# Scalings ahead of transposes made as products with diagonal matrices in a gated int8 layer and mixture-of-experts kernel

**Profiler page.** One profiled execution on the slowest core, in us unless ns is written; L12 is line 12 of the kernel. 1 busy time (PEld: TensorE's weight loads), 2 busy tenths in 40 slices (PEclk: granted clock), 3 DMA queues, 4 the chain that ended last, 5 costly groups with the idle time before them and its releaser, 6 DMA issues.

```text
span 106.4 us, 2184 instructions
## 1 busy us (share of the span) xinstructions
PE 94.4 (89%) x729; PEld 80.2 (75%) x729; DVE 83.6 (79%) x244; ACT 71.7 (67%) x158; POOL 58.5 (55%) x102
## 2 busy tenths in 40 slices
PE   0996879998787999999999999999999999999940
PEld 0334457977645977889879998999989999899930
DVE  1499999999894799999668499999959659397510
ACT  5003999999899899935635919997839658395000
POOL 6063679898988589968777401461705206051141
PEclk9999999999999999999999999999999999999998
DMA  1889498969991683410387899999999801001011
GB/s 8 282 261 368 149 366 302 338 202 399 324 331 38 184 306 108 165 35 6 99 292 293 252 346 389 366 361 332 329 421 356 294 7 42 8 0 55 0 49 49
DMA packets 14602, 22.66 MB, mean 213 GB/s; under 512 B 1287, under 2 KB 13063, under 8 KB 13568
## 3 DMA queue, kind: packets, MB, share of 16 engines
q1 hardware_dynamic: 13824, 20.46, 56.1%
q0 software_dynamic: 768, 2.07, 5.4%
HBM read 20.46 MB, written 2.10 MB: 212 GB/s over the span
## 4 chain that ended last, share of the span: by engine, by line
PE 52%; DVE 31%; issue 4%; POOL 4%; DMA 3%; POOLq 1%; ACT 1%; DVEq 0%
PE bk L1430 27%; PE bk L1441 13%; PE bk L1443 6%; DVE am L806 4%; DMA x<-in_x 3%; DVE x L887 3%; DVE st L730 3%; DVE am L753 2%; DVE am L759 2%; PE bk L1377 2%; POOL sc L382 2%; PE bk L1414 2%; DVE am L866 1%; POOLq L39 1%; DVE prio L902 1%
## 5 line engine op out<-in xcount | busy, mean ns | idle before, releaser
L499 POOL DMA_INDIRECT out<-xrow,sidx x8 | 13.4, 1676 | 30.7 <-DVE xrow L1053 23.0
L1430 PE MATMUL bk<-rows_w,w_sb 128*128 128x128 f32 x192 | 23.1, 276 | 0.1
L1430 PEld LDWEIGHTS bk<-rows_w,w_sb 128*128 128x128 f32 x192 | 22.2, 192 | 0.4 <-DVE rows_w L993 0.2
L1441 PE MATMUL bk<-w2p,hh 128*128 128x512 f32 x56 | 20.8, 410 | 0.3
L1443 PE MATMUL bk<-w2p,hl 128*128 128x256 f32 x56 | 15.7, 281 | 0.0
L591 ACT ACTIVATE w2p<-w_sb 128x1024 fp32r<-128x1024 f32 x12 | 12.3, 1053 | 5.0 <-PE bk L1443 5.0
L1041 DVE TENSOR_TENSOR hl<-bk,hh 128x512 fp32r<-128x512 f32 x16 | 10.8, 687 | 5.4 <-ACT hh L612 5.4
L1032 DVE TENSOR_TENSOR w2p<-w_sb,w2p 128x1024 fp32r<-128x1024 f32 (+1 forms) x13 | 14.4, 1136 | 0.3
L1441 PEld LDWEIGHTS bk<-w2p,hh 128*128 128x128 f32 x56 | 10.6, 188 | 2.8 <-issue 0.6
L605 ACT ACTIVATE bk<-bk 128x512 f32<-128x512 f32 x16 | 9.4, 586 | 3.6 <-PE bk L1430 3.6
L1248 PE MATMUL bk<-identb,upper 128*128 128x512 bf16 x29 | 9.1, 456 | 2.7 <-POOL upper L312 2.7
(11 more groups left out here) (177 smaller groups left out, 225.3 us busy)
## 6 DMA issues: line engine op xcount, KB each, us to landing
w_sb<-in_w SPq DMA_DIRECT2D x12, 1024.0 KB, 6.8
x<-in_x SPq DMA_DIRECT2D x4, 256.0 KB, 4.1
cw<-in_ctx_gu SPq DMA_DIRECT2D x4, 256.0 KB, 4.9
cw<-in_w SPq DMA_DIRECT2D x1, 1024.0 KB, 5.5
out<-x SPq DMA_DIRECT2D x4, 256.0 KB, 2.5
x<-in_w SPq DMA_DIRECT2D x1, 1024.0 KB, 5.6
wide_a<-in_w SPq DMA_DIRECT2D x1, 1024.0 KB, 5.2
wide_b<-in_w SPq DMA_DIRECT2D x1, 1024.0 KB, 8.3
```

Source lines behind the costliest of these rows:

```text
L499: nc.gpsimd.indirect_dma_start(out_rows, bass.IndirectOffsetOnAxis(ap=sidx[:, e:e + 1], axis=0), yo[:, e % 2, :], None, bounds_check=last_ ...
L1430: ins = nc.tensor.matmul(HB[e % 2][:, m, n * C:(n + 1) * C], wv[:, k, f:f + P], xgT[:, e % B, k], start=(k == 0), stop=(k == K - 1))
L1441: nc.tensor.matmul(YB[e % 2], hh[:, e % 2, n], w2p[:, e % 2, n].rearrange("p a d -> p (a d)"), start=(n == 0), stop=False)
```

**Old kernel.**

| what | value |
|---|---|
| time, median of 3 runs | 108.38 us (108.36 to 108.96) |
| the profiled execution: time, span | 108.19 us, 106.4 us |
| TensorE busy | 94.4 us (89%) |
| VectorE busy | 83.6 us (79%) |
| ScalarE busy | 71.7 us (67%) |
| GpSimd busy | 58.5 us (55%) |
| mean granted TensorE clock | 0.995 |

**Reference program.**

```python
# x: [4, 256, 256], ctx_gu: [4, 256, 256], ctx_d: [4, 256, 128], E = 8 experts, F = 1024
def smooth_quant_linear(x, w):                 # x: [T, D], w: [O, D]
    amax_x, amax_w = max|x| over rows, max|w| over rows
    s  = sqrt(max(amax_x, EPS) / max(amax_w, EPS))        # one scale for each of the D columns
    xs, ws = x / s, w * s
    x_scale = max(max|xs| over D, EPS) / 127              # one for each row
    w_scale = max(max|ws| over D, EPS) / 127
    x_q, w_q = round(xs / x_scale), round(ws / w_scale)
    return x_q @ w_q.T * x_scale * w_scale.T

h = smooth_quant_linear(layernorm(x), ctx_gu)             # layer 1
gate, up = split(h)
x = x + tanh(g_xattn) * smooth_quant_linear(silu(gate) * up, ctx_d)   # layer 2
# then: top-1 routing with capacity 128, gelu experts (w1, w2), added to x with tanh(g_ffn)
x = x + tanh(g_ffn) * moe(layernorm(x), w_gate, w1, w2)
```

**Change tried.**

`diag1` and `diag2` are square matrices with the scales on the diagonal. In layer 1 the weights are no longer scaled on ScalarE and then transposed: ScalarE scales the identity (128x128 in place of 128x256), and TensorE multiplies the unscaled weights with that diagonal, which transposes and scales them in one product. The activations of layer 1 are treated as before. In layer 2 `scale2` of ScalarE goes away; VectorE makes both diagonals (`diagonal2`), and `turn4` multiplies the unscaled activations and weights with them. The orders of all engines are changed too; some of the `fill` products go, and the two halves of the last expert's second product change places.

```diff
+        diag1 = wide_a[:, :, K * T:K * T + K * P].rearrange("p b (k i) -> p b k i", k=K)
-        aw = wide_b[:, :, 0:2 * T].rearrange("p b (c t) -> p b c t", c=2)
+        diag2 = wide_b[:, :, 0:2 * P].rearrange("p b (c i) -> p b c i", c=2)
...
             # ScalarE, scale1(b, a)
-                    last = nc.scalar.activation(xs1[:, b, c], (bk[b][:, 0, k * T:(k + 1) * T], cw[:, b, k])[a],
-                                                ACT.Identity, scale=sc1[:, b, c:c + 1])
+                    if a == 0:
+                        last = nc.scalar.activation(xs1[:, b, c], bk[b][:, 0, k * T:(k + 1) * T],
+                                                    ACT.Identity, scale=sc1[:, b, c:c + 1])
+                    else:
+                        last = nc.scalar.activation(diag1[:, b, k], ident[:], ACT.Identity, scale=sc1[:, b, c:c + 1])
...
-            def scale2(b):
-                act.wait_ge(scale2_ready, b + 1)
-                nc.scalar.activation(aw[:, b, 0], a_sb[:, b], ACT.Identity, scale=sc3[:, b, 0:1])
-                nc.scalar.activation(aw[:, b, 1], dw[:, b], ACT.Identity,
-                                     scale=sc3[:, b, 1:2]).then_inc(scaled2, 1)
...
             # ScalarE, order after silu(2)
-            scale2(0)
             move1(3)
-            move_row1(3)
-            scale2(1)
+            tanh_gates()
+            quantise2(0)
             silu(3)
-            quantise2(0)
-            scale2(2)
-            tanh_gates()
+            split_high(0, 0)
             quantise2(1)
-            scale2(3)
             move2(0)
+            quantise2(2)
             move2(1)
-            quantise2(2)
             quantise2(3)
...
             # VectorE
+            def diagonal2(b):
+                dve.wait_ge(scale2_ready, b + 1)
+                if b == 0:
+                    dve.wait_ge(consts, 3)
+                for a in range(2):
+                    last = nc.vector.tensor_scalar(diag2[:, b, a], ident[:], sc3[:, b, a:a + 1], None, ALU.mult)
+                last.then_inc(diag2_ready, 1)
...
             # TensorE, turn2(b, a)
-                        ins = nc.tensor.transpose(bk[b][:, a, j * D + k * P:j * D + (k + 1) * P],
-                                                  xs1[:, b, a * K + k, j * P:(j + 1) * P], ident[:])
+                        dst = bk[b][:, a, j * D + k * P:j * D + (k + 1) * P]
+                        if a == 0:
+                            ins = nc.tensor.transpose(dst, xs1[:, b, k, j * P:(j + 1) * P], ident[:])
+                        else:
+                            ins = nc.tensor.matmul(dst, cw[:, b, k, j * P:(j + 1) * P], diag1[:, b, k], start=True,
+                                                   stop=True)
...
             # TensorE, turn4(b)
-                pe.wait_ge(scaled2, b + 1)
+                pe.wait_ge(diag2_ready, b + 1)
...
-                        ins = nc.tensor.transpose(bk[b][:, 0, c * I:(c + 1) * I], aw[:, b, a, j * P:(j + 1) * P],
-                                                  ident[:])
+                        ins = nc.tensor.matmul(bk[b][:, 0, c * I:(c + 1) * I],
+                                               (a_sb, dw)[a][:, b, j * P:(j + 1) * P], diag2[:, b, a],
+                                               start=True, stop=True)
...
             # TensorE, order
             product1(3)
-            fill(0, 1, 2)
             turn4(1)
-            fill(1, 1, 4)
+            turn4(2)
             turn5(0)
-            fill(2, 1, 1)
-            turn4(2)
+            turn4(3)
             turn5(1)
-            turn4(3)
...
+            last_out_high()
             last_out_low()
-            last_out_high()
```

More of the change, by code:

```diff
@@ L210, in gated_smoothquant_moe_kernel @@
         ratio2_ready, scale2_ready = sem("ratio2_ready"), sem("scale2_ready")
-        scaled2, t4_ready, q2s_ready, recip2_ready = sem("scaled2"), sem("t4_ready"), sem("q2s_ready"), sem("recip2_ready")
+        diag2_ready, t4_ready, q2s_ready, recip2_ready = sem("diag2_ready"), sem("t4_ready"), sem("q2s_ready"), sem("recip2_ready")
         scales_out_ready = sem("scales_out_ready")
@@ L272, in _ @@
                 load_w2(e)
-            sp.wait_ge(scaled1[1], B)
+            sp.wait_ge(t2_ready[1], B)
             load_w2(3)
@@ L434, in _ @@
             root1(1)
+            rstd1(3)
             root1(2)
-            rstd1(3)
             shift1(3)
@@ L440, in _ @@
             round1(0, 1)
+            round1(0, 0)
             gate_w(1)
-            round1(0, 0)
+            gate_w(2)
             root1(3)
@@ L445, in _ @@
             more_consts()
-            gate_w(2)
             round1(1, 1)
+            gate_w(3)
             round1(2, 1)
@@ L450, in _ @@
             act_product(0)
-            gate_w(3)
             round1(3, 1)
             root2(0)
+            act_product(1)
             round1(3, 0)
-            act_product(1)
             act_product(2)
             root2(1)
+            row_part(0)
             root2(2)
-            row_part(0)
-            row_part(1)
+            scales_out(0)
             act_product(3)
@@ L463, in _ @@
             root2(3)
+            scales_out(1)
+            row_part(1)
             round2(1)
-            scales_out(0)
-            scales_out(1)
+            round2(2)
             row_part(2)
-            row_part(3)
             scales_out(2)
-            round2(2)
             scales_out(3)
             round2(3)
+            row_part(3)
             rstd2(0)
@@ L479, in _ @@
             rstd2(2)
+            rstd2(3)
             norm2(2, 0)
-            rstd2(3)
             norm2(3, 0)
@@ L506, in _ @@
             act.wait_ge(dve_consts, 1)
+            act.wait_ge(consts, 3)
             nc.scalar.activation(unused[:], mhalf[:, 0:1], ACT.Silu)
@@ L645, in _ @@
             quantise1(2, 0)
+            silu(0)
+            move1(1)
+            quantise1(3, 1)
             move_row1(1)
-            silu(0)
-            quantise1(3, 1)
-            move1(1)
             move1(2)
-            quantise1(3, 0)
             move_row1(2)
             silu(1)
+            quantise1(3, 0)
             silu(2)
-            scale2(0)
+            move_row1(3)
             move1(3)
-            move_row1(3)
-            scale2(1)
+            tanh_gates()
+            quantise2(0)
             silu(3)
-            quantise2(0)
-            scale2(2)
-            tanh_gates()
+            split_high(0, 0)
             quantise2(1)
-            scale2(3)
             move2(0)
+            quantise2(2)
             move2(1)
-            quantise2(2)
             quantise2(3)
@@ L670, in _ @@
             move2(2)
+            move2(3)
             square2(1)
-            move2(3)
-            split_high(0, 0)
             square2(2)
             square2(3)
-            gelu_table()
+            split_high(0, 1)
             first_turned()
-            split_high(0, 1)
             gelu(0, 0)
             hidden_high(0, 0)
+            half_logits()
             gelu(0, 1)
             hidden_high(0, 1)
+            split_high(1, 0)
             turned(1)
-            half_logits()
-            split_high(1, 0)
+            split_high(1, 1)
             turned(2)
-            split_high(1, 1)
             gelu(1, 0)
             hidden_high(1, 0)
+            gelu_table()
             gelu(1, 1)
+            turned(3)
             hidden_high(1, 1)
-            turned(3)
             for e in range(2, E):
@@ L1072, in _ @@
             aggr(1)
+            norm1(0)
             var(1)
-            norm1(0)
             amax_w(0)
@@ L1077, in _ @@
             guard_w(0)
+            amax_w(1)
             aggr(2)
-            amax_x(0)
+            guard_w(1)
             recip_w(0)
             var(2)
+            amax_x(0)
+            recip_w(1)
             floor_w(0)
             product_w(0)
-            amax_w(1)
+            amax_x(1)
             ratio1(0)
-            guard_w(1)
+            floor_w(1)
+            product_w(1)
+            bn(3)
+            ratio1(1)
             amax_w(2)
-            recip_w(1)
-            amax_x(1)
-            floor_w(1)
+            aggr(3)
             guard_w(2)
-            product_w(1)
+            var(3)
             recip_w(2)
-            ratio1(1)
-            bn(3)
             amax_x(2)
@@ L1098, in _ @@
             product_w(2)
+            mean_eps(0)
             ratio1(2)
-            aggr(3)
+            amax2(0, 1)
+            mean_eps(1)
+            guard2(0, 1)
+            amax_w(3)
+            recip2(0, 1)
+            amax2(1, 0)
+            amax2(0, 0)
+            guard2(1, 0)
             centre_w()
[L1102 to L1105, removed]
             guard2(0, 0)
-            recip2(0, 1)
-            mean_eps(2)
-            amax2(1, 0)
+            guard_w(3)
             recip2(0, 0)
-            amax_w(3)
-            guard2(1, 0)
-            guard_w(3)
             amax2(1, 1)
+            recip_w(3)
             recip2(1, 0)
```

(123 more changed lines are left out.)

**After the run.** The kernel now needs 2.4% more time.

The changed kernel took 110.94 us (median of 4 runs, 110.83 to 111.38) against 108.38 us (median of 4 runs, 108.36 to 108.96): 1.0238 times the time before, with an interval of 1.0196 to 1.028. It is 2.4% slower. A run more than 1.5% above the fastest of its own kernel counts as slow, and only the other runs are compared. The profiled execution took 110.83 us, with a span of 108.7 us and a mean granted clock of 0.998.

The account below looks back on a forecast made before the run. The prediction took a nearly full ScalarE to bound the first 48 us, with VectorE as full up to 31 us. Its terms, -1.7 - 0.3 + 0.5 = -1.5 us, gave 106.9 us, range 105.4 to 108.5 us.

Parts of the forecast that it names:

- the order among the experts: Behind the first expert's product: the experts' new order may close 0.3 us of TensorE's waits.
- ScalarE as the limit of the layers: First 48 us: ScalarE, nine tenths or more busy in most slices, sheds work; about 1.7 us less to first expert's product.
- The 3.7 us that leave ScalarE: Second layer: its scalings, about 0.93 us a batch, leave ScalarE, 3.7 us for four batches.
- the two later batches' scalings: Second layer: 1.9 us among the quantisings that end the layer, counted as about 1.7 us less.
- The row that was read as a wait for ScalarE's scaling: Near 34 us, second layer: VectorE's row maxima stood 1.42 us until TensorE turned a tile ScalarE had scaled just before.
- TensorE's products: Products with the diagonals: 0.24 us each, four of them under 1 us, little more than the transposes.
- VectorE's diagonals: Second layer: two 128x128 scalings a batch added to VectorE, 0.45 us for the pair, 1.8 us in all.
- The end: End of the kernel: two additions follow TensorE in place of one, 0.5 us more.
- The path to slower that the prediction named: Around 30 us: without fill products TensorE idles, its clock falls from 2.4 to 1.2 GHz, 110 us; slower had chance 0.09.

**Why the prediction was wrong.**

**The main cause.** The changed kernel is slower by 2.4% mainly because VectorE's new order puts the softmax behind the line that waits for the gathered rows of the fourth expert (`expert_in(3)`). VectorE stood there for 2.51 us, the softmax ended at 60.4 us, and TensorE's product with it (`slot_gates`) stood for 1.40 us. With that single line put back the kernel took 109.13 us in place of 110.94 us (ratios 1.007 and 1.0238, 1.8 us); the same line swapped in the kernel before made that one slower by 1.8 us (110.51 us, ratio 1.0162). The other 0.5 us is the end of the kernel, told last in this section.

**The step that failed with the largest price: the order among the experts.** The prediction gave it a gain of 0.3 us, with no row for it. The stretch from the first expert's product to the last addition that follows TensorE at once took 1.64 us more (56.03 us in place of 54.39 us). TensorE's own order does fill its gaps earlier: the first turn of gathered rows moved ahead of two of the products, and with the softmax put back the stretch took 54.17 us, 0.22 us less than before. What VectorE waits for is not in the prediction. VectorE took its functions in the order of its list: the softmax had its input from ScalarE at 51.50 us, and VectorE stood idle from 54.55 us, but the softmax began at 57.48 us, behind the line that stood for the rows. When `slot_gates` was moved behind TensorE's next product, so that it no longer stood in front of work that was ready, the time did not fall (110.58 and 111.44 us): TensorE stood 1.67 us for VectorE one step later. Why the rows land when they do is only read, not tested: the gather shown in the chain began at 52.21 us and landed 4.82 us later, and in that time the share of busy DMA engines was 0.83, with a 1 MB load of weights, issued at 51.86 us, under way for 4.8 us. The Trainium skill, Trainium Kernel Development and Optimization, section Key Constraints, says that DMAs issued from SP, ACT and POOL queues all run on the same 16 DMA engines and interleave; the trace agrees in so far as that load from SP and the gather from POOL overlap from 52.21 us to near 56.7 us.

**The step that failed with the forecast gain: ScalarE as the limit of the layers.** The 3.7 us that leave ScalarE were right (25.27 to 21.59 us busy between 20 and 48 us), but none of it came back: the first expert began 0.15 us later, in place of 1.7 us earlier. A busy share of nine tenths was taken for the limit. VectorE had nearly the same share (24.89 of 28 us), and the chain of waits of the kernel before goes through it: from 20 us to the first expert's product its pieces add up to 16.9 us on VectorE and 0.9 us on ScalarE. Those 0.9 us are the second batch's scalings (29.32 to 30.23 us); the two later batches' scalings, from which the 1.7 us were to come, are not on it.

The row that was read as a wait for ScalarE's scaling, VectorE's row maxima standing still for 1.42 us until 34.11 us, was not one. The maxima waited for the third batch's tile, and these lines of the kernel before show its two scalings and its turn:

```profile
31.60 0.52 ACT L558 ACTIVATE wide_b<-wide_a,sc 128x256 f32<-128x256 f32 x1
32.00 0.52 ACT L559 ACTIVATE wide_b<-dw,sc 128x256 f32<-128x256 f32 x1
...
33.48 0.60 PE L1325 MATMUL bk<-ident,wide_b 128*128 128x128 f32 x4
```

ScalarE was done at 32.52 us, 0.96 us before TensorE turned the tile; TensorE had other functions ahead of it in its order (`turn5(0)`, which itself stood 0.41 us for GpSimd, and a fill product). The scalings that the prediction put "just before", at 33.51 and 33.92 us, are the last batch's; they ended at 34.44 us, and their tile was turned at 35.16 us.

With the diagonals alone, and every other order as before, the kernel took 110.94 us (ratio 1.0236): ScalarE stood 3.2 us for VectorE's `gate_up`, which had VectorE's own diagonals in front of it. With the first layer's diagonals alone it took 108.17 us (ratio 0.9994). So the second layer's diagonals cost time in those places of VectorE's order, and the new orders of the first 48 us, with the fill products that went, took that back, up to the 0.15 us. Which of them did that was not tried.

**A term that was mis-sized: TensorE's products.** For the last batch VectorE's diagonals took 0.50 us where ScalarE's scalings took 0.93 us, close to the forecast (0.45 and 0.93 us). The four products that follow took 1.16 us (from 34.22 to 35.38 us; the trace has two records for each product and one for each transpose), and the four transposes that they replace 0.63 us in the kernel before:

```profile
35.16 0.63 PE L1325 MATMUL bk<-ident,wide_b 128*128 128x128 f32 x4
```

The prediction had them "under 1 us, little more than the transposes". The 0.5 us more on TensorE use up the 0.43 us that the scaling saves: the two steps add up to 1.66 us in place of 1.56 us. The last batch's row maxima did begin 0.43 us earlier than before (35.41 and 35.84 us), as its turn had moved ahead of `turn5(1)` in TensorE's order; but the addition of the layer's result to `x` then stood 0.68 us for TensorE and began at 37.20 us in place of 36.94 us.

**What was right.** The end: with the halves of the last expert swapped, two additions follow TensorE in place of one. Putting them back, with the softmax put back as well, took 108.66 us against 109.13 us with the softmax alone (ratios 1.002 and 1.007): 0.5 us, the term's size. The path to slower that the prediction named did not come: with fill products gone the granted clock stayed at 0.998. That the measured 110.94 us lies near the 110 us of that path is chance.

**What to carry to other kernels.**

Before an order is judged, read for each engine which line of it waits for a DMA and what stands behind that line; work that another engine needs, and that has its inputs, goes ahead of it. An engine that is nine tenths busy is the limit only if what ends last waits for it: add up the chain of waits by engine (here 16.9 us on VectorE and 0.9 us on ScalarE), see whether the neighbour is as full, and then whether work moved there comes to stand in front of what everybody waits for. When a scaling is folded into a transpose as a product, weigh the longer product (here 0.5 us more for four tiles) against the scaling that goes.

**What the runs showed of the hardware that was not expected.**

One of VectorE's 128x128 scalings of the identity took 0.78 us (27.32 to 28.10 us in the kernel with the diagonals alone in the old orders), where the eight of the changed kernel took 0.27 to 0.34 us. GpSimd's product of `silu` and `up` ran from 27.29 to 28.02 us, nearly the same time. In the changed kernel a diagonal and such a product overlapped too (from 26.41 us), and there it was GpSimd's that grew, to 0.83 us from the 0.72 to 0.75 us of the other three; but one of these three, of 0.75 us, also began beside a diagonal (31.07 us). That one holds the other up is suggested by some of the times; it was not tested.
